# Spline graph convolution on one core: the hot table of the products in PSUM instead of SBUF

### Which function is being tuned?

```python
b0 = _quad_basis(pseudo[:, 0])          # 3 values per edge
b1 = _quad_basis(pseudo[:, 1])
B = (b0[:, :, None] * b1[:, None, :]).reshape(E, 9)
x_src = x[src]
msg = sum(B[:, k:k+1] * (x_src @ W[k]) for k in range(9))
out = segment_sum(msg, dst, n_nodes) + x @ root + bias
...
h = relu(spline_conv(x, ...W1)); h = relu(spline_conv(h, ...W2))
x = layernorm(x + h)
```

### What was edited?

`hot` loses its SBUF tensor of 14 x 8 words per partition. It becomes a view of the words 280 to 391 of the first aggregation bank, behind the words that the matmuls of line 604 write. `make_hot` writes it there, and `make_rhs` reads it from there; `basis`, `relT`, `window_i` and `rhs` stay in SBUF.

```diff
@@ -127,7 +127,6 @@
 
         idx = sb("idx", [E, Q, DT], i32)
         xg = sb("xg", [E, 2, BT, C])
-        hot = sb("hot", [E, BT, W])
         rhs = sb("rhs", [E, BT, K, W])
 
@@ -153,6 +152,8 @@
         ps_d = [bank[:, i] for i in range(4)]
         ps_t = [bank[:, 4 + i] for i in range(4)]
         ps_g = ps_e[1]
+        FREE = max(SIZES) * KH * W
+        hot = ps_e[0][:, FREE:FREE + BT * W].rearrange("p (t w) -> p t w", w=W)
 
         s_pads = sem("s_pads")
```

### What does the profiler show before the change?

How to read it: one execution, slowest core, us unless ns; L and a number is a source line. 1 busy time by engine, 2 the same in 40 slices (tenths; PEclk the granted TensorE clock), 3 DMA queues, 4 the chain that set the end, 5 groups by cost and what they waited for, 6 DMA issues and landing times.

```text
span 1481.6 us, 53101 instructions
## 1 busy us (share of the span) xinstructions
PE 1371.0 (93%) x19848; PEld 1319.1 (89%) x19848; DVE 1195.5 (81%) x5042; ACT 189.2 (13%) x420; POOL 1085.6 (73%) x1063
## 2 busy tenths in 40 slices
PE   3799999999999999999689999999999999999975
PEld 2799999999999999999469999999999999999962
DVE  7988887988898878888668888888798888888863
ACT  5300101111010101010130101101010101010002
POOL 8667777777777777777467777777777777777751
PEclk9999999999999999999799999999999999999987
DMA  4111111111211111111021111111111112111110
GB/s 104 25 37 37 39 38 39 37 40 38 42 39 38 39 38 39 37 39 39 14 46 40 38 39 38 39 41 38 37 40 39 39 38 39 37 39 39 34 23 22
DMA packets 59734, 57.04 MB, mean 38 GB/s; under 512 B 28612, under 2 KB 42612, under 8 KB 59483
## 3 DMA queue, kind: packets, MB, share of 16 engines
q0 software_dynamic: 33152, 34.01, 13.2%
q1 hardware_dynamic: 26428, 21.56, 4.9%
HBM read 53.70 MB, written 1.80 MB: 37 GB/s over the span
## 4 chain that ended last, share of the span: by engine, by line
PE 41%; POOL 25%; issue 16%; DVE 9%; DMA 5%; DVEq 1%; ACT 1%; POOLq 0%; SPq 0%
PE bank L586 32%; POOL xg L341 25%; PE bank L604 7%; DVE stage L711 3%; DMA xg<-h_dram,idx 3%; PE bank L648 2%; DVE acc L837 2%; DMA xg<-in_x_dram,idx 2%; DVEq L826 1%; DVE rhs L730 1%; DVE stage L678 1%; DVE basis L306 1%; DMA stage<-in_src_dram 0%; DVEq L837 0%; DVE hot L723 0%
## 5 line engine op out<-in xcount | busy, mean ns | idle before, releaser
L586 PE MATMUL bank<-parts,stage 125*128 125x192 bf16 x13300 | 1121.9, 246 | 19.8 <-DVE stage L711 12.8
L586 PEld LDWEIGHTS bank<-parts,stage 125*128 125x128 bf16 x13300 | 1093.7, 98 | 27.7 <-DVE stage L711 15.5
L711 DVE TENSOR_SCALAR stage<-src_p 125x640 bf16<-125x640 f16 (+1 forms) x2800 | 841.5, 327 | 7.0 <-PE bank L586 4.5
L341 POOL DMA_INDIRECT xg<-in_x_dram,idx x518 | 527.4, 1018 | 171.7 <-issue 163.1
L341 POOL DMA_INDIRECT xg<-h_dram,idx x518 | 519.2, 1002 | 165.2 <-issue 158.8
L837 DVE TENSOR_TENSOR acc<-acc,bank 128x40 f32 x1568 | 298.2, 190 | 218.0 <-PE bank L604 110.4
L604 PEld LDWEIGHTS bank<-rhs,xg 128*64 128x64 f32 x6272 | 196.7, 140 | 61.5 <-issue 46.0
L604 PE MATMUL bank<-rhs,xg 128*64 128x40 f32 (+1 forms) x6272 | 208.1, 228 | 42.0 <-DMA xg<-h_dram,idx 24.1
L445 ACT COPY xg<-bank 128x320 f32<-128x320 f32 x112 | 46.3, 413 | 1204.5 <-PE bank L586 1204.5
L730 DVE TENSOR_TENSOR rhs<-basis,hot 128x504 f32<-128x504 f32 x224 | 143.1, 680 | 14.8 <-DVE hot L723 0.2
L420 ACT ACTIVATE src_p<-src_b,lane 125x640 f16<-125x640 f16 x110 | 88.4, 804 | 2.8 <-issue 2.3
(11 more groups left out here) (74 smaller groups left out, 157.3 us busy)
## 6 DMA issues: line engine op xcount, KB each, us to landing
src_b<-src_dram SPq DMA_DIRECT2D x84, 156.2 KB
xg<-in_x_dram,idx POOLq DMA_INDIRECT x518
xg<-h_dram,idx POOLq DMA_INDIRECT x518
src_b<-src_dram SPq DMA_DIRECT2D x28, 125.0 KB
x_rows<-in_x_dram SPq DMA_DIRECT2D x1, 781.2 KB
stage<-in_edge_attr_dram SPq DMA_DIRECT2D x1, 768.0 KB
h_dram<-h_rows SPq DMA_DIRECT2D x4, 125.0 KB
out_dram<-h_rows SPq DMA_DIRECT2D x4, 125.0 KB
```

What stands on the lines that cost most here:

```text
L341: pool.indirect_dma_start(xg[:, b % 2, t, :], None, table, bass.IndirectOffsetOnAxis(idx[:, b, t:t + 1], 0),).then_inc(s_gather[b], 16)
L586: last = nc.tensor.matmul(ps_p[b % 2][:, r, 0:3 * C], pick[:, j, r * E:(r + 1) * E], parts[:, j].rearrange("p n c -> p (n c)"),  start=(j ...
L711: return nc.vector.tensor_scalar(pick[:, j, 0:n], src_p[:, b % 2, 0:n], float(P * j - MID), None, ALU.is_equal)
```

### What were the times without the change?

| what | before |
|---|---|
| time, median of 3 (lowest to highest) | 1480.69 us (1480.32 to 1481.96) |
| the profiled execution: time, span | 1483.38 us, 1481.6 us |
| TensorE matmul busy | 1371.0 us (93%) |
| VectorE busy | 1195.5 us (81%) |
| GpSimd busy | 1085.6 us (73%) |
| ScalarE busy | 189.2 us (13%) |
| chain of waits, by engine | PE 41%, POOL 25%, issue 16%, DVE 9%, DMA 5% |

### Faster or slower?

Faster: a run takes 1.3% less time than it did.

The changed kernel takes 1459.97 us (median of 4 runs, 1457.76 to 1462.09), the kernel before on the same chip 1480.51 us (1479.43 to 1481.96): a ratio of 0.987, 95% interval 0.9853 to 0.9887. It is 20.5 us faster.

What follows compares the result with a forecast made beforehand. GpSimd's gathers and TensorE were taken to bound it in a close race; of 34 us of GpSimd's time, 11 to 17 us return, 11 us taken off: 1470 us, range 1452 to 1483 us. The products' 9.6 us lie mostly off the path.

Steps and rivals of the forecast that it cites:

- GpSimd and TensorE run a close race: Bound where the change acts: GpSimd issues 1,036 gathers back to back; TensorE, busy 1371.0 us, waits 41.0 us for them.
- The products themselves become longer: Direct term on VectorE's 224 products: at most 43 ns more each, 9.6 us over the kernel, mostly off the path.
- Two SBUF operands are what holds GpSimd up: Indirect term, gathers issued beside products: up to 0.30 us back in each of 112 bodies, 34 us of GpSimd's time.
- a third to a half of 0.30 us in each of 112 bodies: Share of GpSimd's 34 us expected back, as products meet gathers in varying phase: 11 to 17 us, 11 us taken off.
- the one pair that had been looked at: Timeline before: a gather during two products took 1.25 us, the next, under two adds with a PSUM operand, 0.95 us.
- The strongest way to the other side: VectorE's work in general delays gathers; longer products delay TensorE's masks, adding 9.6 us: 1490 us; slower by over 0.2%: 0.17.

### Why the prediction held, and which step of it was too small

The main cause, shown: a gather that GpSimd started while VectorE ran a product with both operands in SBUF took longer, by the rest of that product less some 130 ns. With the table in PSUM no product delays a gather. Before, 111 gathers started inside the 112 pairs of products and lost 28.1 us together; after, 110 did and lost 0.0 us. Gathers that start during a mask lost 35.7 us after and 32.3 us before, so GpSimd, which issues its 1,036 gathers one behind the other, was busy 24.6 us less in all. The kernel became 20.5 us faster.

- *GpSimd and TensorE run a close race, with TensorE waiting 41.0 us for gathers.* Right. That wait fell to 9.8 us, and GpSimd's share of the chain from 25% to 7%. The waits for VectorE's masks rose from 12.8 to 18.5 us.
- *The products themselves become longer by at most 43 ns each, 9.6 us in all, from an add with one PSUM operand at 459 ns for 320 elements.* That little would change was right; the sign was the other one: 680 to 676 ns, 1.0 us less in all. The table's own instruction went from 269 to 272 ns. The 459 ns were misread: they are the mean of 84 adds of 320 elements and 28 of 256, by the lines below of the kernel before. The straight line through 477 and 407 ns gives an estimate of 678 ns for 504 elements.

```profile
L810 DVE TENSOR_TENSOR xg<-xg,bank 128x320 f32<-128x320 f32 x84 | 40.0, 477 | 0.0
...
L810 DVE TENSOR_TENSOR xg<-xg,bank 128x256 f32<-128x256 f32 x28 | 11.4, 407 | 0.0
```

- *Two SBUF operands are what holds GpSimd up.* Right for the products. With the two products of a body in one kernel, one with a PSUM operand and one with both operands in SBUF, and of the same length (679 and 677 ns), 59 gathers that started in the first lost nothing and 52 that started in the second lost 250 ns each on average. That kernel took 1469.35 us, between 1479.53 us with the table in SBUF and 1459.97 us with it in PSUM. But they are not all that holds GpSimd up: a mask reads one tensor, in SBUF, and the gathers that start during masks lose more than those of the products did (32.3 us before).
- *The products do not meet every gather in the same phase, so a third to a half of 0.30 us in each of 112 bodies, 34 us, comes back: 11 to 17 us, of which 11 us are taken off.* This step failed: the term was too small. GpSimd got back 24.6 us, 0.22 us in each body. The phase does vary, but a pair of products lasts 1.28 us and gathers start some 1.3 us apart (1.01 us each and 0.3 us between them), so nearly every pair catches the start of one gather, wherever it lies. That could be read from the profile of the kernel before. The delay is then the rest of the product that runs, less some 130 ns: 253 ns on average, close to the 0.30 us of the one pair that had been looked at. The time came out at 1459.97 us, inside the range of 1452 to 1483 us and 10 us below the 1470 us forecast: 20.5 us were gained where 11 had been counted. The width of the range covered this miss, not the sum.
- *The strongest way to the other side, that the delay comes from VectorE's work in general and longer products delay the masks.* It did not come. With one more VectorE instruction per body, which put VectorE's busy time back to 1195.0 us, and the table in PSUM, the kernel took 1456.69 us: that much more VectorE work costs nothing here. Nor does the place of the other SBUF tensors set the time, since with an unused tensor kept in the old room it took 1459.46 us. And not all VectorE work delays a gather: 78 gathers that started during an add with one PSUM operand (lines 811 and 817) in the changed kernel lost 1.6 ns on average. The masks do delay gathers, before and after.

The Trainium skill, page "SBUF — State Buffer", section "Who interferes with whom", says that a VectorE instruction with two SBUF inputs contends with a GpSimd instruction that reads SBUF, and one with at most one SBUF input outside the two-port modes does not. The trace agrees for these gathers and the products, with 250 ns of delay against 0 ns; in which mode the masks run, no run shows. The same section says that the order of issue decides who blocks. The traces show that it goes either way: the gather that had started 0.24 us ahead of a pair took its 0.94 us undisturbed, and with both halves of the table in SBUF 15 products were the ones to wait. Those waited some 70 ns, though their gathers took 0.94 us and are recorded 38 to 45 ns behind them, so the recorded starts do not give the order.

Left open: VectorE's masks became 7 ns shorter on average (327 to 320 ns, 19.2 us of busy time). Of this, some 12 us lie in the first three masks behind each pair (118.0 to 105.6 us together), and this part goes with the delayed gathers: with one half of the table in SBUF these masks took 109.4 us, with both 117.9 us, with both in PSUM 104.0 us. That a delayed gather runs on into them is a likely reason, and no run isolated it. The rest seems to go with the places of the other SBUF tensors, since with an unused tensor in the old room all masks took 829.9 us, against 841.5 us before and 822.3 us after. As that kernel was as fast as the changed one, this rest is not what set the end.

### What carries over to other kernels?

When GpSimd issues gathers back to back and sets the pace, look at which VectorE instructions run when a gather starts. Here a product with both tensors in SBUF delayed that gather almost to the product's own end, and moving one operand to free PSUM words took the delay away at no cost in the instruction itself (676 against 680 ns). Look at the others too: the masks, with one tensor in SBUF, delayed gathers as well, and their 35.7 us are still there. To size the delay, compare the length of the VectorE stretch with the spacing of the gathers, not the overlap: a stretch as long as the spacing catches a start nearly every time, and the cost here was on average 253 ns, somewhat over a third of one product of 680 ns.

### What did the runs show that was not expected?

- The delay falls on the start of a gather. In the kernel before, the 111 gathers that started inside a pair were delayed by the rest of the running product less about 130 ns, while 43 that started 0.1 to 0.3 us ahead of a pair, and so ran beside its first product for most of their 0.94 us, took on average 1 ns less than usual.
- Such a gather did not hold up the products either: over the 224 products of the kernel before, the shortest took 674 ns and the longest 691 ns. A gather that starts just after a product's start can: with both halves of the table in SBUF, 15 gathers that started 38 to 45 ns after one took no longer than usual, and these products took some 70 ns more.
- The masks follow the same rule as the products. Of the 589 gathers that started during a mask in the kernel before, 375 were over 20 ns late, and those with more than 160 ns of the mask left by the rest of the mask less about 130 ns. Another 118 with that much left were not late; all of these started within 41 ns of the mask's start, and their masks took 364 ns on average, where the other masks in which a gather starts took 307 ns.
- Splitting the table into two instructions, with both halves in PSUM, left VectorE busy for 11.9 us more (1183.1 to 1195.0 us), yet the kernel was 2.8 us faster than with the unsplit table and the same addresses (1456.69 against 1459.46 us). This stays unexplained.
